# Moving h by groups of eight channels, and loading the composites once with a GpSimd copy to the other partitions

## The chip, the cores and the metric

One Trainium2 chip; the program runs on 8 cores, each with its own image of a batch of eight, and no core talks to another. The time is device microseconds of the slowest core. Engines are named as in the profile: PE is TensorE, DVE VectorE, ACT ScalarE, POOL GpSimd, SP SyncE, which issues all DMAs here.

## What is computed

```python
# x: 64 channels, 256 x 256 pixels a core; C = 256 inner channels; P = 8
x = conv1x1(x, w_in) + b_in                       # 64 -> 256 channels
xf = rfft2(patches of 8 x 8 of x) * fft_filter    # one filter per channel
x = irfft2(xf)                                    # back to pixels
x = conv7x7(x, w_dw, groups=C) + b_dw             # depthwise
x = gelu(x, approximate=False)
x = conv1x1(x, w_out) + b_out                     # 256 -> 64 channels
```

## The kernel before

The filter of a patch and the 7 x 7 convolution behind it are both linear in a channel, so the kernel makes one "composite" matrix per channel from them and applies that with matmuls. Products in fp32r are made exact enough by splitting each operand in a high part (the value rounded to fp32r) and a low part (the rest).

**Stage 1** (`conv_in_beside_composites`) computes h, the first convolution, strip by strip (16 strips of 16 rows of pixels), and between these matmuls the composites of all channels. h lies in SBUF as 128 partitions (the pixels of a block of 16 x 8) x 256 channels x 32 block columns. A finished strip is stored to the DRAM tensor `hidden` in eight pieces (`store`, L186); two buffers take turns, `h_first` and `h_last`. The last strip stays in SBUF, in `h_last`. The composites go to the DRAM tensor `composites`, four channels (a group, `GRP`) at a time, as 64 partitions x 14 rows x 4 channels x 14.

**Stage 2** (`composites_applied_then_conv_out`) runs over the 256 channels, 64 groups of four.

- SyncE loads h of a group (`load_h`, L516: 960 KB, 7,680 bytes a partition) into one of two slots, the composites of a group (`load_e`, L510: three DMAs, rows 0 to 13 on partitions 0 to 63, rows 8 to 21 on partitions 64 to 127, rows 16 to 21 on partitions 0 to 63 again) into one of three slots of `eraw`, and stores g (`store_g`: four DMAs into `direct`, which stays in SBUF, L524, and two into the DRAM tensor `gelu`, L529). Its order is written out by hand (L565 to L570): for each group k it loads h of k+2, the composites of k+4, stores g of k. `load_h` waits until VectorE has read the group that is in the slot; `load_e` until VectorE (`e_lo`) and GpSimd (`e_under`) have read theirs.
- GpSimd copies the strip that stayed in SBUF into the h slot (`put_last`, L711, 128 elements a partition), then makes the low part of the lower rows of the composites (L725, two subtractions, 64 partitions x 144 and 192 elements).
- ScalarE makes the high part of the composites (L659, two groups ahead) and two copies of h's high part to shifted places (L651), and applies gelu to the result (L682).
- VectorE makes h's high part with the bias (L768), in two of four channels a low part of the next group's composites (L736, 512 and 384 elements), h's low part (L776), and two copies to partitions 0 to 63 (L777, L781). Three slots (`V_SLOTS`) let it run up to three channels ahead of TensorE.
- TensorE makes 18 matmuls a channel (L616), and waits for each channel's copies, for `e_lo` and for `e_under` of the group.

**Stage 3** multiplies g by `w_out`, from `direct` (16 of the 128 pixels of a block, for both halves of the channels) and from `gelu`, and stores y. `direct` is one array over both halves: that of channels 128 to 255 is first written at channel 128.

Of the kernel before, what the change touches and what calls it, by code (L numbers as in the profile page):

```python
# [24 lines left out]
F32 = mybir.dt.float32  # L25
# [22 lines left out]
def wait(eng, sem, count):  # L48

    if count > 0:  # L50
        eng.wait_ge(sem, count)
# [18 lines left out]
def conv_in_beside_composites(nc, sems, x, w_in_t, filt_t, wdw_t, cos_c, tap_c, e_dram, h_dram, h_last):  # L70
# [10 lines left out]
    C = w_in_t.shape[1]  # L81
# [5 lines left out]
    BX = W // BLK_X  # L87
# [12 lines left out]
    E_SLOTS = 3  # L100
# [30 lines left out]
    with ExitStack() as ctx:  # L131
# [13 lines left out]
        hs = (h_first, h_last)  # L145
# [5 lines left out]
        raw_zero, high, mixed, w_split = n_.sem("raw_zero"), n_.sem("high"), n_.sem("mixed"), n_.sem("w_split")  # L151
# [21 lines left out]
        def _(sp):  # L173
# [28 lines left out]
            for kind, a in steps:  # L202
                if kind == "set":
                    u, m = divmod(a, SETS)
# [194 lines left out]
def composites_applied_then_conv_out(nc, sems, b_in_r, b_dw_r, e_dram, h_dram, h_last, w_out_t, b_out_c, g_dram, y):  # L399
# [7 lines left out]


    GROUPS, _, STORED, _, BX = h_dram.shape
    BY = STORED + 1  # L410
    C, D = w_out_t.shape
    W = y.shape[2]
    TY, TX = BY + 1, BX + 1
# [28 lines left out]
    with ExitStack() as ctx:  # L442
# [3 lines left out]
        w_parts = o.sbuf("w_parts", [128, KH, 2, D])  # L446
        bias = o.sbuf("bias", [D, 1])
        direct = o.sbuf("direct", [128, KH, DIRECT, TY - 1, TX])
        mem = ExitStack()
# [14 lines left out]

        yb = h_last[0:2 * D].rearrange("p c b -> p (c b)")[:, 0:(TY - 1) * W].rearrange("p (t w) -> p t w", w=W)
        ps = o.psum("ps", [128, BUFS, 2 * BANK])
        b_loaded = n.sem("b_loaded")
        e_loaded = [n.sem(f"e_loaded{i}") for i in range(E_SLOTS)]
        h_loaded, h_put = [n.sem(f"h_loaded{i}") for i in range(2)], n.sem("h_put")
        raw_zero, zero = n.sem("eraw_zero"), n.sem("zero")  # L470
        h_hi, h_lo = n.sem("h_hi"), n.sem("h_lo")

        lower_dve, lower_act = n.sem("lower_dve"), n.sem("lower_act")
        e_hi, e_lo, e_under = n.sem("e_hi"), n.sem("e_lo"), n.sem("e_under")
        mm_done, g_done = n.sem("mm_done"), n.sem("g_done")
# [13 lines left out]
        block = ctx.enter_context(nc.Block())  # L489

        def window(q):

            c0 = 1 if q % BLK_X < HALO else 0
            if q < DIRECT:
                return direct[:, :, q, :, c0:c0 + BX]
            i, l = divmod(q - DIRECT, LOAD)
            return graw[:, i % SLOTS, :, l, :, c0:c0 + BX]

        @block.sync
        def _(sp):  # L500
            def load_e(k):

                wait(sp, e_lo, 2 * (k - E_SLOTS + 1))
                wait(sp, e_under, 2 * (k - E_SLOTS + 1))
                row = GRP * SPREAD
                dst = eraw[:, k % E_SLOTS].rearrange("p r c x -> p (r c x)")

                for parts, r0, y0 in ((slice(0, 64), 0, 0), (slice(64, 128), PATCH, 0), (slice(0, 64), BLK_Y, PATCH)):
                    rows = SPREAD - y0
                    sp.dma_start(dst[parts, r0 * row:(r0 + rows) * row],  # L510
                                 e_dram[k][:, y0 * row:]).then_inc(e_loaded[k % E_SLOTS], DMA)

            def load_h(k):

                wait(sp, h_lo, GRP * (k - 1))
                sp.dma_start(h[:, k % 2, 0:STORED].rearrange("p y j b -> p (y j b)"),  # L516
                             h_dram[k].rearrange("p y j b -> p (y j b)")).then_inc(h_loaded[k % 2], DMA)

# [34 lines left out]

            load_h(0)
            for t, src in ((b_in, b_in_r), (b_dw, b_dw_r)):
# [89 lines left out]
        def _(act):  # L645
# [58 lines left out]
        @block.gpsimd  # L704
        def _(pool):
            def put_last(k):

                wait(pool, h_lo, GRP * (k - 1))

                wait(pool, e_under, 2 * (k - 1))  # L710
                nc.gpsimd.tensor_copy(h[:, k % 2, STORED], h_last[:, k * GRP:(k + 1) * GRP, :]).then_inc(h_put, 1)  # L711

            put_last(0)

            pool.wait_ge(zero, 13)
            for k in range(GROUPS):
                if k + 1 < GROUPS:
                    put_last(k + 1)
                pool.wait_ge(h_put, min(k + 2, GROUPS))

                pool.wait_ge(e_hi, 2 * (k + 1))
                for half, dx in ((slice(0, 64), 1), (slice(64, 128), 0)):
                    comp = eraw[half, k % E_SLOTS, BLK_Y:ROWS_R, :, REACH[dx]].rearrange("p r c x -> p c r x")
                    cols = comp.shape[3]
                    nc.gpsimd.tensor_tensor(real(elo_under[half, k % E_SLOTS, :, :, 0:cols]), comp,  # L725
                                            ehi[half, k % E_SLOTS, :, dx, BLK_Y:ROWS_R, 0:cols], ALU.subtract
                                            ).then_inc(e_under, 1)

        @block.vector
        def _(dve):  # L730
# [24 lines left out]
            for c in range(C):  # L755
                k, j = divmod(c, GRP)
                if j == 0:

                    dve.wait_ge(h_loaded[k % 2], DMA * (k // 2 + 1))
                    dve.wait_ge(h_put, k + 1)  # L760
                src = h[:, k % 2, :, j, :]
                inside = slice(PAD, PAD + BX)
# [35 lines left out]
def program(nc, x, w_in_t, b_in_r, filt_t, wdw_t, b_dw_r, w_out_t, b_out_c, cos_c, tap_c, y):  # L798
# [4 lines left out]
    e_dram = nc.dram_tensor("composites", [C // GRP, PATCH * PATCH, SPREAD * GRP * SPREAD], F32).ap()  # L803
    h_dram = nc.dram_tensor("hidden", [C // GRP, 128, BY - 1, GRP, BX], F32).ap()
    g_dram = nc.dram_tensor("gelu", [C, 128, BY * (BX + 1)], F32).ap()
# [61 lines left out]
```

## Time and profile before

| | us |
|---|---|
| median of 3 runs (1366.28 to 1381.23) | 1369.69 |
| the profiled run | 1363.37 |
| its slowest core, 7, first to last instruction | 1361.6 |
| its fastest core, 5 | 1343.5 |
| start of the first load of stage 2, core 7 | 403.33 |
| VectorE's starts of L768 in stage 2, core 7 | 413.3 to 1086.2 |

The profile is of one execution. Times within it are counted from the first instruction of a core. The clock is that which TensorE was granted, as a share of 2.4 GHz, in the mean over a stretch. A DMA share of 1 means that all 16 DMA engines have a packet under way all the time.

### The profile page before, as it was taken

How to read it: one execution, taken by the hardware profiler on the slowest of the kernel's cores; microseconds unless marked ns; L12 is line 12 of the kernel's file. 1: busy time of each engine (PE TensorE's matmuls, PEld its weight loads, DVE VectorE, ACT ScalarE, POOL GpSimd, SP SyncE). 2: the span in 40 equal slices, each digit the busy share in tenths (PEclk: the TensorE clock that was granted, in tenths of full speed). 3: DMA queues.
4: the chain of work that ended last, by engine and by line, in shares of the span. 5: the costliest groups of instructions: out<-in, count | busy, mean ns of one | idle time of the engine just before them, and what ended most of it. 6: DMA issues, size and time to landing. Idle time of an engine off the chain costs nothing.

```text
span 1361.6 us, 23444 instructions; the slowest of 8 cores (1343.5 to 1361.6 us)
## 1 busy us (share of the span) xinstructions
PE 1219.4 (90%) x8464; PEld 1089.8 (80%) x8464; DVE 1076.9 (79%) x1672; ACT 989.0 (73%) x1390; POOL 111.6 (8%) x197
## 2 busy tenths in 40 slices
PE   2999999999965999999989999989999978887776
PEld 2999999999965989898989999989999944433332
DVE  4657666676756989888989998988998969998887
ACT  2546555555635888878978887878888868887775
POOL 0000000000001111111112111111111100000000
PEclk9878887778876888788878887878887878998999
DMA  8499999899976988898989988889898679999994
GB/s 181 94 277 263 245 272 286 208 288 257 265 214 163 262 230 248 235 229 241 262 231 254 259 244 236 262 231 239 242 265 242 186 239 340 328 330 324 325 314 124
DMA packets 257240, 338.07 MB, mean 248 GB/s; under 512 B 14860, under 2 KB 199782, under 8 KB 250086
## 3 DMA queue, kind: packets, MB, share of 16 engines
q1 hardware_dynamic: 257126, 336.57, 88.6%
q8 instruction: 69, 1.13, 0.4%
q14 instruction: 45, 0.37, 0.1%
HBM read 174.77 MB, written 153.09 MB: 241 GB/s over the span
## 4 chain that ended last, share of the span: by engine, by line
DMA 29%; DVE 26%; PE 7%; issue 4%; ACT 3%; SPq 1%; ACTq 0%
DMA sp_h<-hidden 24%; DVE sp_lo L776 7%; DVE sp_hi L768 5%; DMA y<-h_last 5%; PE out_ps L616 4%; PE out_ps L631 3%; DVE sp_beside L777 3%; DVE sp_elo L736 3%; DVE h_last L795 3%; DVE out_graw L792 3%; DVE sp_low L781 3%; ACT out_ghi L699 2%; DMA sp_eraw<-composites 1%; DVE out_direct L792 1%; SPq L510 0%
## 5 line engine op out<-in xcount | busy, mean ns | idle before, releaser
L616 PE MATMUL out_ps<-sp_hi,sp_ehi 128*128 128x272 f32 (+1 forms) x1024 | 322.1, 315 | 48.9 <-DVE sp_low L781 48.9
L616 PE MATMUL out_ps<-sp_hi,sp_elo 128*128 128x272 f32 (+1 forms) x1024 | 316.9, 309 | 0.0
L616 PE MATMUL out_ps<-sp_lo,sp_ehi 128*128 128x272 f32 (+1 forms) x1024 | 316.6, 309 | 0.0
L616 PEld LDWEIGHTS out_ps<-sp_hi,sp_ehi 128*128 128x128 f32 x1024 | 224.7, 219 | 60.8 <-DVE sp_low L781 31.0
L651 ACT CAST sp_low<-sp_hi 64x512 fp32r<-64x512 f32 x256 | 164.5, 643 | 91.5 <-DVE sp_hi L768 85.8
L616 PE MATMUL out_ps<-sp_low,sp_ehi 128*48 128x238 f32 (+3 forms) x1024 | 227.6, 308 | 0.0
L616 PEld LDWEIGHTS out_ps<-sp_lo,sp_ehi 128*128 128x128 f32 x1024 | 227.1, 222 | 0.0
L616 PEld LDWEIGHTS out_ps<-sp_hi,sp_elo 128*128 128x128 f32 x1024 | 224.4, 219 | 0.0
L631 PE MATMUL out_ps<-out_ghi,out_w_parts 128*64 128x512 f32 x512 | 173.5, 422 | 50.6 <-DVE out_graw L792 41.6
L776 DVE SCALAR_TENSOR_TENSOR sp_lo<-sp_h,sp_b_in,sp_hi 128x512 fp32r<-128x512 f32 x256 | 192.2, 751 | 4.6
L682 ACT ACTIVATE sp_g<-out_ps,sp_b_dw 128x561 f32<-128x561 f32 x256 | 186.1, 727 | 8.9 <-PE out_ps L616 5.1
L768 DVE TENSOR_SCALAR sp_hi<-sp_h,sp_b_in 128x512 fp32r<-128x512 f32 x256 | 130.0, 508 | 68.0 <-DMA sp_h<-hidden 55.1
L238 PE MATMUL in_psx<-in_w_hi,in_xsplit 128*128 128x256 f32 x512 | 155.8, 330 | 22.5 <-DVE in_xsplit L354 15.5
L631 PEld LDWEIGHTS out_ps<-out_ghi,out_w_parts 128*64 128x64 f32 x512 | 65.2, 143 | 131.1 <-DVE out_graw L792 84.2
L651 ACT CAST sp_beside<-sp_hi 64x512 fp32r<-64x512 f32 x256 | 163.4, 638 | 0.0
L616 PE MATMUL out_ps<-sp_beside,sp_elo_under 128*48 128x238 f32 (+1 forms) x512 | 159.6, 312 | 0.0
L792 DVE TENSOR_TENSOR out_graw<-out_graw,out_ghi 128x1024 fp32r<-128x1024 f32 x112 | 136.3, 1227 | 23.6 <-ACT out_ghi L699 22.2
L239 PE MATMUL in_psx<-in_w_lo,in_xsplit 128*128 128x256 f32 x512 | 145.9, 310 | 0.0
L616 PEld LDWEIGHTS out_ps<-sp_low,sp_ehi 128*48 128x48 f32 x1024 | 139.0, 137 | 0.2
L238 PEld LDWEIGHTS in_psx<-in_w_hi,in_xsplit 128*128 128x128 f32 x512 | 115.5, 226 | 25.0 <-issue 17.9
L702 ACT ACTIVATE h_last<-out_ps,out_bias 64x512 f32<-64x512 f32 x64 | 82.3, 1286 | 51.4 <-PE out_ps L631 38.3
L239 PEld LDWEIGHTS in_psx<-in_w_lo,in_xsplit 128*128 128x128 f32 x512 | 116.1, 227 | 0.0
(68 smaller groups left out, 2037.3 us busy)
## 6 DMA issues: line engine op xcount, KB each, us to landing
sp_h<-hidden SPq DMA_DIRECT2D x64, 960.0 KB, 11.6
out_graw<-gelu SPq DMA_DIRECT2D x54, 1056.0 KB, 14.0
gelu<-sp_g SPq DMA_DIRECT2D x64, 726.0 KB
hidden<-in_h_first SPq DMA_DIRECT2D x64, 512.0 KB, 5.0
hidden<-h_last SPq DMA_DIRECT2D x56, 512.0 KB, 6.7
sp_eraw<-composites SPq DMA_DIRECT2D x128, 196.0 KB, 7.1
in_xs<-x SPq DMA_DIRECT2D x32, 512.0 KB, 8.5
y<-h_last SPq DMA_DIRECT2D x16, 1024.0 KB, 12.9
```

The lines of the kernel that those rows point to most:

```text
L238: pe.matmul(out, lhs, real(whi[:, :]), start=True, stop=False)
L239: mm = pe.matmul(out, lhs, real(wlo[:, :]), start=False, stop=True)
L616: mm = pe.matmul(bank[0:reached, r0 + dy - t0:r1 + dy - t0, 0:cols], real(e.rearrange("p y x -> p (y x)")), real(v[:, c % V_SLOTS, r0:r1, ...
L631: mm = pe.matmul(y_ps[0:D, q % NB].rearrange("p (t c) -> p t c", c=BX), real(w_parts[:, f, a]), real(v[:, f]), start=i == 0, stop=i == len ...
L651: done = act.copy(real(t[64:128, c % V_SLOTS, :, PAD:PAD + BX]), src)
L682: act.activation(g[:, k % 2, j], ps[:, c % BUFS, AT:AT + TY * TROW].rearrange("p (t c) -> p t c", c=TROW)[:, :, 0:TX], ACT.Gelu, bias=b_dw ...
L702: act.activation(dst, src, ACT.Identity, bias=bias[:, 0:1]).then_inc(y_out[0], 1)
L736: dve.tensor_tensor(real(elo[:, k % E_SLOTS, :, dx, :, 0:cols]), comp, ehi[:, k % E_SLOTS, :, dx, 0:BLK_Y, 0:cols], ALU.subtract).then_inc ...
L768: dve.tensor_scalar(real(big), src, in_bias, None, ALU.add).then_inc(h_hi, 1)
L776: dve.scalar_tensor_tensor(real(rest), src, in_bias, big, ALU.add, ALU.subtract).then_inc(h_lo, 1)
L777: dve.tensor_copy(real(beside[0:64, slot, :, 2 * PAD:2 * PAD + BX]), hi[64:128, slot, :, inside]).then_inc(lower_dve, 1)
L792: dve.tensor_tensor(real(window(q)), window(q), ghi[:, q % HI_SLOTS], ALU.subtract).then_inc(g_lo, 1)
```

## The change

- The DRAM tensor `hidden` is laid out in groups of eight channels: the stores of stage 1 write runs of 1,024 bytes where they wrote 512, and a load takes 1,920 KB, 15,360 bytes a partition, half as often.
- Stage 2 has three h slots of eight channels for the first 128 channels: one of its own, in the memory of the two old ones, and two in the part of `direct` that isn't written yet (`h_lent`). For the second 128 channels it has two: the first half of `h_last`, whose contents have been used by then (`in_last`), and its own. The first load is cut in two DMAs, so that VectorE can begin on four channels.
- A group's composites are loaded once, to partitions 64 to 127 (196 KB). GpSimd copies all 14 rows, and rows 16 to 21 once more, to partitions 0 to 63 (`copy_composites`, 784 and 336 elements a partition). ScalarE waits for these copies too.
- GpSimd's order becomes: the composites of groups 0 to 2; then for each group k `put_last` of the next eight channels if k is even, the two subtractions of group k, and the copies of the composites of group k+3.
- SyncE asks for h every second group: two loads ahead in the first half, one ahead in the second.

```diff
+HGRP = 8
-                sp.dma_start(h_view[u, :, c0 // GRP:c1 // GRP, :],
-                             hs[u % 2][:, c0:c1, :].rearrange("p (g j) b -> p g (j b)", j=GRP)
+                sp.dma_start(h_view[u, :, c0 // HGRP:c1 // HGRP, :],
+                             hs[u % 2][:, c0:c1, :].rearrange("p (g j) b -> p g (j b)", j=HGRP)
...
+        lent.sbuf("kept", [128, DIRECT, TY - 1, TX])
+        h_lent = lent.sbuf("h", [128, 2, BY, HGRP, BX])
-        h = n.sbuf("h", [128, 2, BY, GRP, BX])
+        h_own = n.sbuf("h", [128, BY, HGRP, BX])
+        h_slots = [(h_own[:], h_lent[:, 0], h_lent[:, 1])[k % H_SLOTS] for k in range(HALF)]
+        h_slots += [(in_last, h_own[:])[k % 2] for k in range(HALF, H_GROUPS)]
...
+        def free_from(k):
+            return HGRP * (k - H_SLOTS + 1 if k < HALF else k - 1)
...
-                for parts, r0, y0 in ((slice(0, 64), 0, 0), (slice(64, 128), PATCH, 0), (slice(0, 64), BLK_Y, PATCH)):
-                    rows = SPREAD - y0
-                    sp.dma_start(dst[parts, r0 * row:(r0 + rows) * row],
-                                 e_dram[k][:, y0 * row:]).then_inc(e_loaded[k % E_SLOTS], DMA)
+                dst = eraw[64:128, k % E_SLOTS].rearrange("p r c x -> p (r c x)")
+                sp.dma_start(dst[:, PATCH * row:(PATCH + SPREAD) * row], e_dram[k]).then_inc(e_loaded[k % E_SLOTS], DMA)
...
             def load_h(k):
-                wait(sp, h_lo, GRP * (k - 1))
+                if k == HALF:
+                    sp.wait_ge(h_put, HALF)
+                else:
+                    wait(sp, h_lo, free_from(k))
...
             for k in range(GROUPS):
-                if k + 2 < GROUPS:
-                    load_h(k + 2)
+                kh, odd = divmod(k, HGRP // GRP)
+                if not odd:
+                    if kh + 2 <= HALF:
+                        load_h(kh + 2)
+                    elif HALF < kh + 1 < H_GROUPS:
+                        load_h(kh + 1)
                 if k + E_SLOTS + 1 < GROUPS:
                     load_e(k + E_SLOTS + 1)
                 store_g(k)
...
-                act.wait_ge(e_loaded[k % E_SLOTS], 3 * DMA * (k // E_SLOTS + 1))
+                act.wait_ge(e_loaded[k % E_SLOTS], DMA * (k // E_SLOTS + 1))
+                act.wait_ge(e_copied, 2 * (k + 1))
...
+            def copy_composites(k):
+                pool.wait_ge(e_loaded[k % E_SLOTS], DMA * (k // E_SLOTS + 1))
+                for rows, src in ((slice(0, SPREAD), slice(PATCH, ROWS_R)), (slice(BLK_Y, ROWS_R), slice(BLK_Y, ROWS_R))):
+                    nc.gpsimd.tensor_copy(eraw[0:64, k % E_SLOTS, rows], eraw[64:128, k % E_SLOTS, src]
+                                          ).then_inc(e_copied, 1)
...
+                if k + E_SLOTS < GROUPS:
+                    pool.wait_ge(e_under, 2 * (k + 1))
+                    copy_composites(k + E_SLOTS)
+                    pool.wait_ge(e_copied, 2 * (k + E_SLOTS + 1))
```

## Rows read from the trace of the kernel before

**Rows 1.** The list of cores: span and mean granted TensorE clock.
```profile
core 0: 1347.7 us, clock 0.961
...
core 7: 1361.6 us, clock 0.825
```

**Rows 2.** Stretches of core 7: busy us by engine, clock, DMA share, GB/s.
```profile
200.00:300.00 100.00, 96.17 (x832) 94.97 (x831) 66.18 (x81) 57.45 (x83) 0.00 (x0) 0.79 1.00 261
700.00:800.00 100.00, 98.31 (x708) 96.55 (x707) 90.80 (x177) 87.20 (x138) 17.53 (x30) 0.80 0.90 246
1120.00:1200.00 80.00, 67.80 (x251) 33.15 (x248) 74.51 (x63) 66.20 (x63) 0.00 (x0) 0.90 0.99 330
```

**Rows 3.** The list of waits of core 7: total us, times, longest.
```profile
DVE sp_hi L768 <- DMA sp_h<-hidden: 55.1, 44, 4.0
PE out_ps L616 <- DVE sp_low L781: 48.9, 16, 26.1
...
DVE in_h_first L313 <- DMA hidden<-in_h_first: 23.9, 7, 5.1
```

**Rows 4.** Timeline of core 7 at the start of stage 2: start, us, instruction.
```profile
403.33 0.32 SPq L516 DMA_DIRECT2D sp_h<-hidden  x1
...
421.19 1.35 ACT L659 CAST sp_ehi<-sp_eraw 128x704 fp32r<-128x704 f32 x2 [3.04 <-DMA sp_eraw<-composites]
...
424.19 0.49 DVE L768 TENSOR_SCALAR sp_hi<-sp_h,sp_b_in 128x512 fp32r<-128x512 f32 x1
```

**Rows 5.** The tile sp_h on core 7: ns min/median/max, first and last start.
```profile
L768 DVE TENSOR_SCALAR sp_hi<-sp_h,sp_b_in x256: 487/489/867, 413.3 to 1086.2; 128x512 fp32r<-128x512 f32 x128
L776 DVE SCALAR_TENSOR_TENSOR sp_lo<-sp_h,sp_b_in,sp_hi x256: 739/752/951, 422.6 to 1086.7; 128x512 fp32r<-128x512 f32 x128
...
DMA to landing us min/median/max: 5.8/11.6/15.4
```

**Rows 6.** Timeline of core 7, VectorE alone, around one group's end.
```profile
1040.27 0.49 DVE L768 TENSOR_SCALAR sp_hi<-sp_h,sp_b_in 128x512 fp32r<-128x512 f32 x1 [3.38 <-DMA sp_h<-hidden]
1040.67 0.68 DVE L736 TENSOR_TENSOR sp_elo<-sp_eraw,sp_ehi 128x512 fp32r<-128x512 f32 x1
...
1042.40 0.42 DVE L781 CAST sp_low<-sp_lo 64x512 fp32r<-64x512 f32 x1
1042.85 0.49 DVE L768 TENSOR_SCALAR sp_hi<-sp_h,sp_b_in 128x512 fp32r<-128x512 f32 x1
...
1047.40 0.49 DVE L768 TENSOR_SCALAR sp_hi<-sp_h,sp_b_in 128x512 fp32r<-128x512 f32 x1
...
1049.05 0.51 DVE L781 CAST sp_low<-sp_lo 64x512 fp32r<-64x512 f32 x1
1049.59 0.61 DVE L768 TENSOR_SCALAR sp_hi<-sp_h,sp_b_in 128x512 fp32r<-128x512 f32 x1
1050.12 1.07 DVE L736 TENSOR_TENSOR sp_elo<-sp_eraw,sp_ehi 128x512 fp32r<-128x512 f32 x1
...
1052.68 0.49 DVE L768 TENSOR_SCALAR sp_hi<-sp_h,sp_b_in 128x512 fp32r<-128x512 f32 x1
```

**Rows 7.** DMA issues of core 7: count, KB each, median us to landing.
```profile
hidden<-in_h_first SPq DMA_DIRECT2D x64, 512.0 KB, 5.0
...
sp_eraw<-composites SPq DMA_DIRECT2D x128, 196.0 KB, 7.1
```

**Rows 8.** Timeline of core 7, VectorE and SyncE, in one group.
```profile
695.46 0.49 DVE L768 TENSOR_SCALAR sp_hi<-sp_h,sp_b_in 128x512 fp32r<-128x512 f32 x1 [2.63 <-DMA sp_h<-hidden]
...
701.07 1.09 SPq L529 DMA_DIRECT2D gelu<-sp_g  x2
```

**Rows 9.** Groups by form of core 7, GpSimd: count, busy us, mean ns.
```profile
L347 POOL MEMSET h_last<- 128x512 f32 x1 | 0.5, 524 | 0.3 <-POOLq L860 0.3
...
L860 POOL MEMSET const-float32-0.0<- 128x1 f32 x1 | 0.1, 98 | 0.2 <-issue 0.2
```

**Rows 10.** Waits of core 7's SyncE queue.
```profile
SPq L51 <- POOL sp_elo_under L725: 99.9, 61, 4.7
```

More of the change, by code:

```diff
@@ L399, in composites_applied_then_conv_out @@
 def composites_applied_then_conv_out(nc, sems, b_in_r, b_dw_r, e_dram, h_dram, h_last, w_out_t, b_out_c, g_dram, y):
-    GROUPS, _, STORED, _, BX = h_dram.shape
+    H_GROUPS, _, STORED, _, BX = h_dram.shape
     BY = STORED + 1
     C, D = w_out_t.shape
+    GROUPS = C // GRP
+    HALF = H_GROUPS // 2
+    H_SLOTS = 3
     W = y.shape[2]
@@ L447, in composites_applied_then_conv_out @@
         bias = o.sbuf("bias", [D, 1])
+        mem = ExitStack()
+        lent = Stage(nc, sems, mem, "lent")
+        lent.sbuf("kept", [128, DIRECT, TY - 1, TX])
+        h_lent = lent.sbuf("h", [128, 2, BY, HGRP, BX])
+        mem.close()
         direct = o.sbuf("direct", [128, KH, DIRECT, TY - 1, TX])
@@ L465, in composites_applied_then_conv_out @@
         yb = h_last[0:2 * D].rearrange("p c b -> p (c b)")[:, 0:(TY - 1) * W].rearrange("p (t w) -> p t w", w=W)
+        in_last = h_last[:, 0:C // 2, :].rearrange("p c b -> p (c b)").rearrange("p (y j b) -> p y j b",
+                                                                               j=HGRP, b=BX)
+        h_slots = [(h_own[:], h_lent[:, 0], h_lent[:, 1])[k % H_SLOTS] for k in range(HALF)]
+        h_slots += [(in_last, h_own[:])[k % 2] for k in range(HALF, H_GROUPS)]
         ps = o.psum("ps", [128, BUFS, 2 * BANK])
@@ L468, in composites_applied_then_conv_out @@
         e_loaded = [n.sem(f"e_loaded{i}") for i in range(E_SLOTS)]
-        h_loaded, h_put = [n.sem(f"h_loaded{i}") for i in range(2)], n.sem("h_put")
+        h_loaded = [n.sem(f"h_loaded{i}") for i in range(H_SLOTS)]
+        h_early, h_put = n.sem("h_early"), n.sem("h_put")
         raw_zero, zero = n.sem("eraw_zero"), n.sem("zero")
@@ L473, in composites_applied_then_conv_out @@
         lower_dve, lower_act = n.sem("lower_dve"), n.sem("lower_act")
+        e_copied = n.sem("e_copied")
         e_hi, e_lo, e_under = n.sem("e_hi"), n.sem("e_lo"), n.sem("e_under")
@@ L505, in load_e @@
                 row = GRP * SPREAD
-                dst = eraw[:, k % E_SLOTS].rearrange("p r c x -> p (r c x)")
-                for parts, r0, y0 in ((slice(0, 64), 0, 0), (slice(64, 128), PATCH, 0), (slice(0, 64), BLK_Y, PATCH)):
-                    rows = SPREAD - y0
-                    sp.dma_start(dst[parts, r0 * row:(r0 + rows) * row],
-                                 e_dram[k][:, y0 * row:]).then_inc(e_loaded[k % E_SLOTS], DMA)
-            def load_h(k):
-                wait(sp, h_lo, GRP * (k - 1))
-                sp.dma_start(h[:, k % 2, 0:STORED].rearrange("p y j b -> p (y j b)"),
-                             h_dram[k].rearrange("p y j b -> p (y j b)")).then_inc(h_loaded[k % 2], DMA)
+                dst = eraw[64:128, k % E_SLOTS].rearrange("p r c x -> p (r c x)")
+                sp.dma_start(dst[:, PATCH * row:(PATCH + SPREAD) * row], e_dram[k]).then_inc(e_loaded[k % E_SLOTS], DMA)
+            def load_h(k):
+                if k == HALF:
+                    sp.wait_ge(h_put, HALF)
+                else:
+                    wait(sp, h_lo, free_from(k))
+                sp.dma_start(h_slots[k][:, 0:STORED].rearrange("p y j b -> p (y j b)"),
+                             h_dram[k].rearrange("p y j b -> p (y j b)")).then_inc(h_loaded[k % H_SLOTS], DMA)
             def store_g(k):
@@ L552, in store_y @@
                              ).then_inc(y_stored[r % 2], DMA)
-            load_h(0)
+            for j in range(0, HGRP, GRP):
+                sp.dma_start(h_slots[0][:, 0:STORED, j:j + GRP].rearrange("p y j b -> p y (j b)"),
+                             h_dram[0][:, :, j:j + GRP].rearrange("p y j b -> p y (j b)")
+                             ).then_inc(h_loaded[0] if j else h_early, DMA)
             for t, src in ((b_in, b_in_r), (b_dw, b_dw_r)):
@@ L706, in put_last @@
             def put_last(k):
-                wait(pool, h_lo, GRP * (k - 1))
-                wait(pool, e_under, 2 * (k - 1))
-                nc.gpsimd.tensor_copy(h[:, k % 2, STORED], h_last[:, k * GRP:(k + 1) * GRP, :]).then_inc(h_put, 1)
-            put_last(0)
+                wait(pool, h_lo, free_from(k))
+                nc.gpsimd.tensor_copy(h_slots[k][:, STORED], h_last[:, k * HGRP:(k + 1) * HGRP, :]).then_inc(h_put, 1)
+            def copy_composites(k):
[3 more added lines that the diff above has]
+                                          ).then_inc(e_copied, 1)
+            put_last(0)
+            pool.wait_ge(h_put, 1)
+            pool.wait_ge(raw_zero, 2)
+            for k in range(E_SLOTS):
+                copy_composites(k)
+            pool.wait_ge(e_copied, 2 * E_SLOTS)
             pool.wait_ge(zero, 13)
             for k in range(GROUPS):
-                if k + 1 < GROUPS:
-                    put_last(k + 1)
-                pool.wait_ge(h_put, min(k + 2, GROUPS))
+                if k % (HGRP // GRP) == 0 and k // (HGRP // GRP) + 1 < H_GROUPS:
+                    put_last(k // (HGRP // GRP) + 1)
+                    pool.wait_ge(h_put, k // (HGRP // GRP) + 2)
                 pool.wait_ge(e_hi, 2 * (k + 1))
@@ L756, in _ @@
                 k, j = divmod(c, GRP)
[L757 to L761, printed above, removed]
+                kh, jh = divmod(c, HGRP)
+                if c == 0:
+                    dve.wait_ge(h_early, DMA)
+                    dve.wait_ge(h_put, 1)
+                elif c == GRP:
+                    dve.wait_ge(h_loaded[0], DMA)
+                elif jh == 0:
+                    dve.wait_ge(h_loaded[kh % H_SLOTS], DMA * (kh // H_SLOTS + 1))
+                    dve.wait_ge(h_put, kh + 1)
+                src = h_slots[kh][:, :, jh, :]
                 inside = slice(PAD, PAD + BX)
```

2 lines of the change are left out of this document (1 added, 1 removed).

## The prediction, made before the changed kernel ran

> **What bounds the kernel now.** First the list of cores: of the profiled run's 1363.4 us core 7, the slowest, spans 1361.6; core 0 spans 1347.7, with a mean granted TensorE clock of 0.96 (of 2.4 GHz) against 0.82 [rows 1]. So a much slower TensorE costs one per cent, and something else sets most of the time. Next the stretches of core 7: convolution in and composites up to 403 us, the composite matmuls ("stage 2") from 424 to 1094, the last product up to the end. In stage 1 TensorE is busy 96% and the DMA engines read 1.00; in stage 2 TensorE reads 98%, VectorE 91%, DMA 0.90; in stage 3 DMA reads 0.99 [rows 2]. Three things are near their limit in stage 2, so the shares don't decide. The waits do: VectorE, which leads the chain of each channel, stops 44 times for h, 55.1 us in all, and TensorE then waits 48.9 us for VectorE's last copy [rows 3].
>
> The pace of stage 2 is read from the starts of L768, the first VectorE instruction of a channel. Channel 1 starts at 424.19 [rows 4], channel 255 at 1086.2 [rows 5]: 662.0 us for 254 channels, 63.5 groups of four, or 10.43 us a group. What VectorE needs without a wait is read from the starts around one group [rows 6]: 1040.27, 1042.85, 1047.40 and 1049.59 give 2.58 for channel 0 of a group, 4.55 for the next two, 2.19 for the last, 9.32 together. In 2.19 lie 0.09 us that GpSimd's small copy (L711) costs: L781 there takes 0.51, and 0.42 in the channel at 1042.40. So 9.23 is VectorE alone. The next channel 0, for which h was there in time, takes 3.09 instead of 2.58: L736 lasts 1.07 for 0.68 and L768 0.61 for 0.49, while GpSimd runs its two subtractions (L725). That is 0.51. **VectorE's own group with GpSimd's present work is 9.83 us; the other 0.60 of the 10.43 is the wait for h, part of which hides GpSimd.** TensorE's bound on this core: 98.31 us busy for 708 matmuls, 18 a channel, is 2.50 us a channel or 10.0 a group [rows 2].
>
> **What the change does, part by part.**
>
> *Stores of h in runs of 1,024 bytes instead of 512 (stage 1).* Bytes and number of DMAs stay, the pieces halve. VectorE waited 23.9 us for such stores, in 7 places [rows 3]. But TensorE of core 7 idles only 3.8 of the 100 us shown [rows 2], so of 300 us some 11 at most can come back, and a few more from the first 100: bounds 0 and -14. A store of 512 KB lands 5.0 us after its issue [rows 7]; I take a fifth less for each of 7 waits, -5. Cores at full clock gain more, but they aren't the slowest.
>
> *Start of stage 2.* From the first issue at 403.33 to the second channel at 424.19 are 21 us; the composites of group 1 are what ends the wait, ScalarE takes them at 421.19 [rows 4]. The change puts two h loads of double size ahead of them (+1,920 KB) and takes 560 KB of composites away (two groups, 476 to 196 each): +1.36 MB at the 246 GB/s of stage 2 [rows 2] is 5.5 us. Two GpSimd copies come between landing and ScalarE, about 1 us. I take +6; bounds +3 and +10.
>
> *h by eights.* 32 loads of 1,920 KB instead of 64 of 960. Three slots in the first half: load kh+2 is issued when SyncE comes to group 2kh, 14 or so channels ahead of its use (some 35 us) for a load whose half lands in 11.6 us [rows 5, 7]. That wait goes. In the second half there are two slots, and load kh+1 is issued at group 2kh only after SyncE's gelu stores of the group before, which end at 702.16 where VectorE had begun its next group at 695.46 [rows 8]: 6.7 us late. Eight channels later VectorE wants it: at the pace forecast below (21.5 us) that leaves 14.8 us. The load: 11.6 plus the second 960 KB at 246 GB/s, 3.9, less up to 1.1 for the 280 KB of composites that are gone: 14.4 to 15.5. It just about fits. The last load landed after 15.4 at the worst [rows 5], so some will be late: 15 loads by about 0.3 us, +5 with what SyncE's later start adds; bounds 0 and +30 (2 us each).
>
> *Composites loaded once.* One DMA of 196 KB instead of three (196, 196, 84). That lowers the DMA load by 280 KB of some 2,490 a group (960 + 476 + 1,056 of g, the sizes of the code), and of it nothing is on VectorE's path once h is in time.
>
> *GpSimd's new copies.* Per group one of 64 x 784 elements (14 rows of 56) and one of 64 x 336. No row shows them. Bounds per group for what they cost VectorE: below, GpSimd's small copy costs it 0.09 whatever its length, so 0.18; above, the two subtractions cost 0.51 for 144 + 192 elements, 1.5 ns each, so 1.7 us for 1,120. The nearest rows are a copy (0.09 for 128 elements, 0.7 ns each) and GpSimd's fill, (524 - 98) ns for 511 elements, 0.83 ns each [rows 9]: 0.8 to 0.93. I take 0.9. Until now much of GpSimd's work fell into VectorE's wait for h, since both begin where a group ends (the same L736 takes 0.68 after a wait and 1.07 without [rows 6]). That cover is gone with the wait.
>
> The Trainium skill (SBUF — State Buffer, Who interferes with whom) says why: GpSimd has only VectorE's second pair of ports, a VectorE copy or tensor_scalar in its fast mode, or any with two SBUF inputs, and a GpSimd instruction that reads exclude each other, and the second to issue waits for the whole of the first. The longer L736, L768 and L781 agree; by the rule L776, with two inputs, is blocked as well.
>
> From the rows alone that last point is open: L776's median of 752 ns stands at its minimum of 739, so hardly one was held up so far [rows 5]. If L776 isn't held up, its 0.75 of every 2.3 us hides a third of the copies, 0.6 is left, and the change comes out even.
>
> *Sum for VectorE in stage 2:* 9.23 + 0.51 (subtractions, now always in its way) + 0.1 (L711, double size, every second group) + 0.9 = 10.74 a group, above TensorE's 10.0. Against 10.43, times 63.5: +20 us. Bounds: 10.02 gives -26, 11.54 gives +70.
>
> *Together:* -5 + 6 + 20 + 5 = +26 on the profile's own 1363.4, 1389. That run is 6 us under the median of 1369.7 (runs from 1366 to 1381); I take 1390.
>
> **Another wait to watch.** GpSimd now waits in order for the landing of group k+3's composites before it subtracts for group k+1, and SyncE issues the load for k+4 only after that subtraction (it waited 99.9 us for L725 already [rows 10]). Landing, copies, subtraction, next landing form a ring. Over two groups: one landing behind the 1,920 KB of h, about 15, one on an emptier queue, about 4 (composites land in 7.1 now [rows 7]), and twice about 3.5 for GpSimd: 26 against 21.5. It still closes, since a load issued up to 5 us late lands no later behind h. The subtraction of group k is then done some 18.5 us after SyncE's turn for k-2, and TensorE wants it at about 19. What queues behind the waiting GpSimd is TensorE's elo_under; what queues behind SyncE are the gelu stores and, in the second half, h.
>
> **The rivals.**
> - *The stall was the bound, the copies are cheap* (faster). For it: VectorE's stops for h are the largest wait on the path. The group is then TensorE's 10.0: -27, total -5 + 6 - 27 + 0 = -26, 1337. It needs copies below some 0.2 us; the change is faster at all in stage 2 only while they cost VectorE less than 10.43 - 9.84 = 0.59. The rates above say 0.8. Chance 0.18.
> - *Even.* The copies cost 0.45 to 0.65 (some fall beside L776 or a late h), or stage 1 gives back its 14. 1360 to 1380. Chance 0.2.
> - *The ring or the late h loads of the second half bind* (slower still). 2 us per eight channels in the second half, +30, or in both halves, +60: 1420 to 1450. Against it: both sums close, if by under a microsecond. Chance 0.15.
> - *The forecast*, VectorE bound by GpSimd's copies, 1380 to 1415: 0.47.
>
> The Trainium skill (GPSIMD Engine Reference, 3.1 Elementwise) has a one-input loop at 1.03 cycles of 1.2 GHz an element; as an estimate that is 0.96 us for 1,120 elements and +23 for stage 2 instead of +20.
>
> **Numbers.** 1390. Half of *even* and the better end of the ring's case lie inside 1350 to 1425; outside stay the rest of the cheap-copies case and the far end of the ring, 2 in 10. The likeliest case alone is 1380 to 1415. A measurement can tell about 1%, 14 us. Slower by over 1% (above 1383): most of the forecast and all of the ring's case, 0.55; within 1%: 0.25; faster: 0.2.
>
> **What would show it.** The wait of L768 for h near zero in the first half; copies of about 0.8 and 0.45 us on GpSimd, twice a group; L736, L776, L768 with means far above 0.68, 0.75, 0.49; starts of L768 10.7 us a group apart; TensorE idle a little in each channel, on VectorE's copies; stage 2 starting 6 us later against stage 1's end. If the means stay as they are and a group takes 10.0, the port step is wrong. If TensorE waits for GpSimd's L725, or L768 still for h in the second half, the ring or the late load is what binds.

## The result and the profile after

| | before | after |
|---|---|---|
| median, us | 1367.99 (4 runs, 1360.99 to 1381.23) | 1471.14 (4 runs, 1466.87 to 1478.32) |
| the profiled run, its slowest core, us | 1363.37, core 7: 1361.6 | 1478.32, core 3: 1476.5 |
| start of the first load of stage 2 | 403.33 | 403.86 |
| TensorE's composite matmuls, first to last | 669.3 | 771.8 |
| a group of four channels, VectorE's starts | 10.43 | 12.19 in the first half, 12.17 in the second |

The changed kernel takes 1.0778 times as long (95% interval 1.0706 to 1.085); this ratio, as all that follow, leaves out runs in a slower state, in which one die's cores take longer at a lower clock, and so it isn't quite the quotient of the two medians. Of the 115 us between the two slowest cores, 102.5 are stage 2 (771.8 against 669.3) and 7 its start (27.5 us from the end of stage 1 to the first composite matmul, 20.8 before). Stage 1 of these two cores ends 0.5 us apart, and 5 us are in stage 3.

The list of cores of the changed kernel:

```profile
core 3: 1476.5 us, clock 0.806
...
core 7: 1465.2 us, clock 0.928
```

The clock again decides next to nothing: core 7, at 0.928, is only 0.8% ahead of core 3. In the stretches of core 3 (busy us of TensorE, its loads, VectorE, ScalarE and GpSimd; clock; DMA share; GB/s) stage 2 now has no engine near its limit:

```profile
200.00:300.00 100.00, 96.05 (x833) 94.84 (x832) 66.17 (x82) 56.77 (x82) 0.00 (x0) 0.79 0.98 260
...
700.00:800.00 100.00, 87.43 (x593) 84.58 (x593) 81.61 (x148) 73.01 (x114) 25.85 (x36) 0.76 0.69 185
```

Against [rows 2] TensorE falls from 98.31 to 87.43, VectorE from 90.80 to 81.61, the DMA share from 0.90 to 0.69. When all of them get slack at once, that points to a chain of short steps between them. The waits of core 3 (total us, times, longest) show where it runs:

```profile
POOL sp_eraw L742 <- DMA sp_eraw<-composites: 547.9, 63, 16.3
...
PE out_ps L643 <- POOL sp_elo_under L762: 77.6, 27, 5.0
DVE sp_hi L814 <- PE out_ps L643: 72.6, 56, 6.1
...
DVE sp_hi L814 <- DMA sp_h<-hidden: 19.1, 7, 3.9
```

and SyncE's own queue:

```profile
SPq L52 <- POOL sp_elo_under L762: 428.8, 60, 15.5
```

GpSimd stands 547.9 us waiting for composites, TensorE then waits for GpSimd's subtraction L762, VectorE for TensorE, and SyncE waits 428.8 us for the same subtraction, against 99.9 in [rows 10]. The chain that ended last names the ring as well:

```profile
DMA sp_eraw<-composites 31%; POOL sp_elo_under L762 5%; PE out_ps L643 4%; PE out_ps L658 3%; DMA y<-h_last 3%; POOL sp_eraw L742 3%; DVE out_graw L838 3%; DVE h_last L841 3%; ACT out_ghi L727 2%; DVE sp_lo L822 1%; DVE sp_hi L814 1%; DVE sp_beside L823 1%; DVE sp_low L827 1%; DVE out_direct L838 1%; DVE sp_elo L777 1%
```

Two turns of it, read side by side. GpSimd on core 3 (start, us, instruction, idle before it and what ended that):

```profile
706.74 1.48 POOL L742 COPY sp_eraw<-sp_eraw 64x784 f32<-64x784 f32 x2 [8.38 <-DMA sp_eraw<-composites]
708.30 1.28 POOL L762 TENSOR_TENSOR sp_elo_under<-sp_eraw,sp_ehi 64x144 fp32r<-64x144 f32 x2
717.62 1.74 POOL L742 COPY sp_eraw<-sp_eraw 64x784 f32<-64x784 f32 x2 [8.04 <-DMA sp_eraw<-composites]
719.42 0.74 POOL L736 COPY lent_h<-h_last 128x256 f32<-128x256 f32 x1
720.24 1.27 POOL L762 TENSOR_TENSOR sp_elo_under<-sp_eraw,sp_ehi 64x144 fp32r<-64x144 f32 x2
728.53 1.53 POOL L742 COPY sp_eraw<-sp_eraw 64x784 f32<-64x784 f32 x2 [7.02 <-DMA sp_eraw<-composites]
730.14 1.28 POOL L762 TENSOR_TENSOR sp_elo_under<-sp_eraw,sp_ehi 64x144 fp32r<-64x144 f32 x2
```

and SyncE in the same stretch:

```profile
702.54 0.98 SPq L536 DMA_DIRECT2D lent_h<-hidden  x1
709.65 0.49 SPq L528 DMA_DIRECT2D sp_eraw<-composites  x1
710.19 2.76 SPq L544 DMA_DIRECT2D out_direct<-sp_g  x4
...
721.59 0.49 SPq L528 DMA_DIRECT2D sp_eraw<-composites  x1
722.12 2.43 SPq L544 DMA_DIRECT2D out_direct<-sp_g  x4
...
731.49 0.49 SPq L528 DMA_DIRECT2D sp_eraw<-composites  x1
```

Subtraction over at 709.58, load issued at 709.65, landed and copied from 717.62, subtraction over at 721.51, load issued at 721.59, copied from 728.53, subtraction over at 731.42, load at 731.49. The ring has no slack anywhere: each step starts as the one before it ends. In the mean over 46 groups (10 to 55) of core 3: from the issue of a composite load to the start of its copy 9.94 us in even groups (behind an h load that was issued 6.7 us earlier in the median) and 7.31 in odd ones; copies 1.72; from their end to the end of the subtraction 1.79; from there to the next issue 0.08. That is 8.63 + 1.72 + 1.79 + 0.08 = 12.2 us a group, which is the pace. The page's median for the landing is 8.0:

```profile
sp_eraw<-composites SPq DMA_DIRECT2D x64, 196.0 KB, 8.0
```

### The profile page after: what moved, and what is told of

Same layout as the page of the kernel before. It is cut to its first block, busy times and chain, and to the rows that moved or that the text cites. A ratio compares the mean times of both kernels' runs of the same rounds, so it can differ in the third digit from the quotient of the medians.

```text
span 1476.5 us, 23384 instructions; the slowest of 8 cores (1446.8 to 1476.5 us)
## 1 busy us (share of the span) xinstructions
PE 1248.7 (85%) x8464; PEld 1116.3 (76%) x8464; DVE 1130.5 (77%) x1672; ACT 991.1 (67%) x1390; POOL 211.6 (14%) x293
## 4 chain that ended last, share of the span: by engine, by line
DMA 35%; DVE 10%; POOL 9%; PE 8%; issue 8%; ACT 2%; SPq 1%; POOLq 0%; ACTq 0%
DMA sp_eraw<-composites 31%; POOL sp_elo_under L762 5%; PE out_ps L643 4%; PE out_ps L658 3%; DMA y<-h_last 3%; POOL sp_eraw L742 3%; DVE out_graw L838 3%; DVE h_last L841 3%; ACT out_ghi L727 2%; DVE sp_lo L822 1%; DVE sp_hi L814 1%; DVE sp_beside L823 1%; DVE sp_low L827 1%; DVE out_direct L838 1%; DVE sp_elo L777 1%
## 5 line engine op out<-in xcount | busy, mean ns | idle before, releaser
L643 PE MATMUL out_ps<-sp_hi,sp_ehi 128*128 128x272 f32 (+1 forms) x1024 | 333.4, 326 | 123.7 <-POOL sp_elo_under L762 77.6
L643 PEld LDWEIGHTS out_ps<-sp_hi,sp_ehi 128*128 128x128 f32 x1024 | 234.6, 229 | 138.2 <-issue 108.2
L643 PE MATMUL out_ps<-sp_lo,sp_ehi 128*128 128x272 f32 (+1 forms) x1024 | 326.5, 319 | 0.0
L643 PE MATMUL out_ps<-sp_hi,sp_elo 128*128 128x272 f32 (+1 forms) x1024 | 326.0, 318 | 0.0
L643 PEld LDWEIGHTS out_ps<-sp_lo,sp_ehi 128*128 128x128 f32 x1024 | 237.3, 232 | 0.0
L643 PE MATMUL out_ps<-sp_low,sp_ehi 128*48 128x238 f32 (+3 forms) x1024 | 235.7, 316 | 0.0
L643 PEld LDWEIGHTS out_ps<-sp_hi,sp_elo 128*128 128x128 f32 x1024 | 234.2, 229 | 0.0
L742 POOL COPY sp_eraw<-sp_eraw 64x784 f32<-64x784 f32 (+1 forms) x128 | 108.1, 872 | 547.9 <-DMA sp_eraw<-composites 547.9
L823 DVE CAST sp_beside<-sp_hi 64x512 fp32r<-64x512 f32 x256 | 128.4, 502 | 8.0
L827 DVE CAST sp_low<-sp_lo 64x512 fp32r<-64x512 f32 x256 | 124.6, 487 | 0.0
## 6 DMA issues: line engine op xcount, KB each, us to landing
lent_h<-hidden SPq DMA_DIRECT2D x10, 1920.0 KB, 14.8
```

The source lines that it names most:

```text
L643: mm = pe.matmul(bank[0:reached, r0 + dy - t0:r1 + dy - t0, 0:cols], real(e.rearrange("p y x -> p (y x)")), real(v[:, c % V_SLOTS, r0:r1, ...
L742: nc.gpsimd.tensor_copy(eraw[0:64, k % E_SLOTS, rows], eraw[64:128, k % E_SLOTS, src]).then_inc(e_copied, 1)
L823: dve.tensor_copy(real(beside[0:64, slot, :, 2 * PAD:2 * PAD + BX]), hi[64:128, slot, :, inside]).then_inc(lower_dve, 1)
L827: dve.tensor_copy(real(low[0:64, slot, :, inside]), lo[64:128, slot, :, inside]).then_inc(lower_dve, 1)
```

## The experiments

The theories: A, the ring just told. B, VectorE held up by GpSimd's copies. C, the late h loads of the second half. Ratios are to the kernel before on the same chip (its medians there were 1362.72, 1362.74 and 1364.71); "group" is VectorE's time for four channels in each half, in the profile. "Lengthening" is what VectorE's instructions of stage 2 last beyond the same instruction left alone (489 ns for the first of a channel, 751, 423, 421, and 684 or 552 for elo), summed: 22 us in the kernel before on core 7, 0.34 a group, and 75 us, 1.18 a group, in the changed one.

| kernel | median, us | ratio (95%) | group, us |
|---|---|---|---|
| e1, subtract before the wait | 1397.47 | 1.0246 (1.0214 to 1.0279) | 10.48 / 11.8 |
| e2, h by eights alone | 1383.14 | 1.0127 (1.0079 to 1.0175) | 10.2 / 11.5 |
| e3, composites alone | 1426.48 | 1.0439 (1.0393 to 1.0486) | 11.5 / 11.6 |
| e4, copies of one row | 1438.43 | 1.0547 (1.0509 to 1.0586) | 11.8 / 11.8 |
| e10, the wait alone, in before | 1466.46 | 1.0754 (1.0713 to 1.0796) | 12.3 / 12.4 |
| e5, e1 with h asked for earlier | 1360.47 | 0.9986 (0.9956 to 1.0015) | 10.5 / 10.5 |
| e6, e2 with h asked for earlier | 1338.08 | 0.984 (0.9782 to 0.9899) | 10.1 / 10.2 |
| e12, e5 with the copies twice | 1403.73 | 1.0282 (1.0232 to 1.0331) | 11.2 / 11.15 |
| e11, e3 with e1's order | 1374.02 | 1.0065 (1.0038 to 1.0091) | 10.85 / 10.8 |
| e8, e5 with another start | 1353.20 | 0.9921 (0.9888 to 0.9955) | 10.5 / 10.4 |
| e7, e6 with another start | 1331.23 | 0.9784 (0.9721 to 0.9848) | 10.1 / 10.2 |
| e13, e7, composites ahead of h | 1334.78 | 0.9777 (0.9734 to 0.9819) | 10.3 / 10.1 |

**e1: cut the ring.** GpSimd does all the work of the changed kernel, but subtracts for group k+1 before it waits for the landing of k+3. (`subtract(k)` holds the two subtractions that stood in the loop ahead of these lines; `put_last` comes behind the subtractions of group k now.)

```diff
+            subtract(0)
             for k in range(GROUPS):
...
+                if k + 1 < GROUPS:
+                    subtract(k + 1)
                 if k + E_SLOTS < GROUPS:
-                    pool.wait_ge(e_under, 2 * (k + 1))
+                    pool.wait_ge(e_under, 2 * (k + 2))
                     copy_composites(k + E_SLOTS)
```

> All of the change is kept; only GpSimd's order differs: it subtracts for group k+1 before it waits for and copies the composites of group k+3, so the load of group k+4 no longer waits for the landing of group k+3. Theory A, the ring (landing 8.7 us + GpSimd 3.4 us = 12.1 us a group, as L814's starts show in the changed kernel): the ring is cut, a group falls to what VectorE needs with GpSimd's copies in its way, 9.23 + 1.2 = 10.4 us (1.2 is the lengthening of VectorE's means in the changed kernel over the undisturbed ones, summed over a group), and the time to about 1370. GpSimd's wait for composites shrinks and TensorE's wait for L762 disappears. Theory B, the ports alone (the copies hold VectorE so long that a group takes 12): the order changes nothing, 1465 to 1475. Theory C, the large h loads come late: stays above 1430, VectorE waits for h.

The first half falls from 12.2 to 10.48 a group, though copies and subtractions are all there and VectorE's lengthening is 78 us, as large as in the changed kernel (75). TensorE no longer waits for the subtraction at all. The loads land even later than in the changed kernel, and it costs nothing, as GpSimd's wait (304.0 us still) now has nothing behind it that anyone wants soon:

```profile
sp_eraw<-composites SPq DMA_DIRECT2D x64, 196.0 KB, 12.2
```

The second half stays at 11.8, and there VectorE (core 4) waits for h:

```profile
DVE sp_hi L819 <- DMA sp_h<-hidden: 22.9, 8, 4.7
DVE sp_hi L819 <- DMA h_last<-hidden: 20.4, 7, 5.8
```

15 waits, 43.3 us, one for each load of the second half behind its first. So A is right for the larger part, and C, hidden so far by the slow ring, is real: the time is 27 us above the 1370 expected of A.

**e10: the ring alone.** The kernel before, with its three composite loads and no copies, and one wait more:

```diff
                                             ).then_inc(e_under, 1)
+                if k + E_SLOTS < GROUPS:
+                    pool.wait_ge(e_loaded[k % E_SLOTS], 3 * DMA * (k // E_SLOTS + 2))
```

> The kernel before, all loads as they were, no copies; one wait is added: after its subtractions for group k GpSimd waits until the composites of group k+3 have landed. Ring theory: landing of 8 to 10 us plus GpSimd's 1.9 us (L711 and L725) and no cover: 10.5 to 11.5 us a group, 1375 to 1430. If the ring is a matter only of the large h loads or of the copies, nothing changes, 1363.

1.0754 against 1.0778 for the whole change: a wait that brings no work with it costs as much as everything. That the two are so near each other is chance, as the terms below are others than the changed kernel's. GpSimd on core 3 of that run:

```profile
701.33 0.43 POOL L711 COPY sp_h<-h_last 128x128 f32<-128x128 f32 x1 [9.74 <-DMA sp_eraw<-composites]
701.84 1.28 POOL L725 TENSOR_TENSOR sp_elo_under<-sp_eraw,sp_ehi 64x144 fp32r<-64x144 f32 x2
712.82 0.54 POOL L711 COPY sp_h<-h_last 128x128 f32<-128x128 f32 x1 [9.70 <-DMA sp_eraw<-composites]
713.44 1.62 POOL L725 TENSOR_TENSOR sp_elo_under<-sp_eraw,sp_ehi 64x144 fp32r<-64x144 f32 x2
```

Here 9.7 us of idle time end with a landing, and 1.8 to 2.2 go to the rest. In the mean over the same 46 groups: from the issue of the first of the three loads to the landing of the last 10.40 us, from there to the end of the subtraction 1.98, to the next issue 0.07, together 12.45. The changed kernel has 8.63 and 3.51 for the first two: one load lands sooner than three, and the copies are there. Why the expectation fell short: it took 8 to 10 us for the landing. VectorE also waits longer for h in this run (109.6 us against 55.1), as SyncE comes to those loads only behind the composite loads that the ring holds back; how much of the loss is due to that wasn't measured apart.

**e2: h by eights alone.** Composites by three loads as before, no copies (the composite part of the diff taken back).

> Only the first half of the change: h by eight channels with its slots and stores, the composites loaded by three DMAs as before, no copies on GpSimd. Theory A (ring): no ring is left, no wait for h either; a group takes TensorE's 10.0 us, VectorE 9.83, and the time is about 1340 (1325 to 1355), faster than before. Theory B: the same, as its cause is gone too. Theory C (large h loads late): 1400 or more, with VectorE waiting for h in the second half above all.

The first half is at 10.2, near the 10.0 that the expectation took for TensorE, the second at 11.5, with 60.7 us of waits for h in 15 places (core 3):

```profile
DVE sp_hi L802 <- DMA sp_h<-hidden: 34.9, 8, 6.0
...
DVE sp_hi L802 <- DMA h_last<-hidden: 25.8, 7, 4.2
```

Late h loads need no copy and no ring: C is a cost of its own, and in the changed kernel, whose groups are slower, only 34 us of such waits are seen (19.1 and 14.6).

**e3: composites alone.** h by fours, composites by one load, copies, in the changed kernel's order.

> Only the second half of the change: h by four channels as before, composites loaded once and copied by GpSimd, in the order of the changed kernel. Theory A: the ring is whole, each composite load comes behind a 960 KB load of h: about 12 us a group, 1450 to 1480. Theory B: 10.4 plus the wait for h, 1390 to 1420. Theory C: about as before, 1370.

11.5 to 11.65 a group, between A and B's numbers. The ring's terms, of core 2: landing 7.7 in every group (each has its own h load of 960 KB), copies 1.80, subtraction 2.01, issue 0.07: 11.55. A is right in kind; the turn is 0.6 shorter than that of the changed kernel. The landings are what is shorter (7.7 against a mean of 8.63), and no load of 1,920 KB is ahead of every second one here.

**e4: copies of one row.** The landing is waited for, but only one row of 14 and one of 6 is copied:

```diff
-for rows, src in ((slice(0, SPREAD), slice(PATCH, ROWS_R)), (slice(BLK_Y, ROWS_R), slice(BLK_Y, ROWS_R))):
+for rows, src in ((slice(0, 1), slice(PATCH, PATCH + 1)), (slice(BLK_Y, BLK_Y + 1), slice(BLK_Y, BLK_Y + 1))):
```

> The changed kernel with GpSimd's copies cut from 14 and 6 rows to one row each (the composites on the lower 64 partitions stay zero but for these rows, so the result is not the reference's; a memset of VectorE at the start is about 3.5 us longer for it). The wait for the landing and the order stay. Theory A: the ring is shorter by the two copies' data only, 1.7 us of spacing down to about 0.6: about 11.0 us a group, 1400. Theory B: VectorE is free of the long holds, 9.9 us, TensorE's 10.0 decides, about 1345. Theory C: no change, 1470.

B falls as the main cause: VectorE's lengthening drops to 34 us (0.53 a group instead of 1.18), and yet the ratio only falls from 1.0778 to 1.0547. A's number was missed too. The turn lost the 0.9 us of the copies and got a part back in the landing: 11.63 and 6.56, mean 9.10 against 8.63, with 0.81 + 1.79 + 0.08 makes 11.8. A ring through a shared queue isn't a sum of fixed terms.

**e5: e1, and in the second half the h load issued in the middle of the odd group's stores** instead of after them all.

```diff
 for j in ...:                       # the stores of g, in store_g(k)
+    if j == 2 and k % 2 and HALF < (k + 1) // 2 + 1 < H_GROUPS:
+        load_h((k + 1) // 2 + 1)
...
-                    elif HALF < kh + 1 < H_GROUPS:
-                        load_h(kh + 1)
```

> e1 with one step moved: in the second half SyncE asks for the next eight channels of h after the first two of the odd group's four stores into direct, ahead of the last two and of the gelu stores, where e1 asked after all of them. Late-load theory (e1's second half, 11.7 us a group against 10.5 in the first, is the h load of 15.3 us to landing asked for too late: VectorE waits 2 to 3 us for each of 15): 4 to 5 us earlier is enough, the second half falls to 10.5, and the time from 1397 to about 1358. Rival, the memory of the second half (h in the two last slots, direct's second half being written) makes the transfers themselves slower: the landing gets longer and the second half stays above 11.3, 1390.

Met to 3 us. No wait for h is left, both halves run at 10.5, and VectorE of core 0 is busy 97% of a stretch with TensorE at 94% and its clock full:

```profile
700.00:800.00 100.00, 93.81 (x682) 85.94 (x681) 96.95 (x171) 83.89 (x133) 32.23 (x45) 1.00 0.67 199
```

That is the state which the prediction described: VectorE bound, by 9.23 alone plus a lengthening of 79 us, 1.24 a group, sum 10.47 against 10.46 to 10.49 read. e1 less e5 prices C at 37 us.

The edit did more than ask for h 4.6 us earlier (7.7 us after VectorE began on the eight channels before in e1, 3.0 in e5, medians of 15). The loads of the second half also land sooner. In e1, then in e5:

```profile
h_last<-hidden SPq DMA_DIRECT2D x8, 1920.0 KB, 15.2
```

```profile
h_last<-hidden SPq DMA_DIRECT2D x8, 1920.0 KB, 9.6
```

In e1 the load is issued right behind the stores of g into `gelu` (the last of them 0.4 us before it), in e5 ahead of them. Over the eight cores the medians of the second half are 14.5 to 15.7 in e1 and 9.2 to 11.5 in e5. The 37 us are the price of both together.

**e6: the same edit on e2.**

> e2 with the same step moved. Late-load theory: the second half falls from 11.45 to the first half's 10.1 us a group, the time from 1383 to about 1342, faster than the kernel before (1363 on that chip). Rival (slower transfers in the second half): above 1370.

1.6% faster than before (0.984), and met to 4 us. e5 less e6 prices the one-load composites with their copies: +22 us.

**e12: e5 with each pair of copies made twice.**

> e5 with each group's two copies made twice (the second time with the same data). The price of the copies to VectorE measured by itself: e5's 10.46 us a group is 9.23 of VectorE and 1.23 of lengthening, of which the kernel with h by eights and no copies (e6) has 0.57. If VectorE is the bound and is held for the copies' data, the lengthening grows by another 0.7 and the group to 11.15: +44 us, 1404. If GpSimd's own time were the bound (3.5 + 1.7 us, still under 10) or the copies cost nothing: 1360.

43 us for 64 more pairs, 0.68 us a pair, and the lengthening goes from 1.24 to 1.93 a group, 0.7 too: VectorE was the bound of e5, and the copies are paid in its time. GpSimd's copies by form (count; busy us, mean ns; idle before):

```profile
L743 POOL COPY sp_eraw<-sp_eraw 64x784 f32<-64x784 f32 x128 | 126.7, 990 | 190.3 <-DMA sp_eraw<-composites 184.6
L743 POOL COPY sp_eraw<-sp_eraw 64x336 f32<-64x336 f32 x128 | 93.0, 727 | 0.0
```

**e11: e3 with e1's order.**

> e3 (composites loaded once and copied, h by fours as before) with e1's order on GpSimd. Ring theory: of e3's 11.55 us a group the ring goes; what is left is the two h slots' own cycle, two groups in landing (11.6) + VectorE's group (9.23 + 1.2): 11.0 a group, 1395 to 1400. If e3's loss was the ring alone, with VectorE's longer instructions hidden in its wait for h: 10.5, 1365. If the order doesn't matter there: 1426 as e3.

Between the two expectations: 10.8 a group, h late again by 12 to 23 us a core, lengthening 76 us. Taking the ring out of the composites-only kernel gives 52 us back, from 1.0439 to 1.0065.

**e7 and e8: another start.** e6 and e5 with the first loads in the order of need: four channels of h, the biases, the composites of groups 0 to 2, and only then the rest of h and the next eight.

```diff
+first_h(0)                          # four channels; then the biases, as before
...
-load_e(0)
+for k in range(E_SLOTS):
+    load_e(k)
+first_h(GRP)                        # the other four
 load_h(1)
-for k in range(1, E_SLOTS + 1):
-    load_e(k)
+load_e(E_SLOTS)
```

> e6 with the loads at the start of stage 2 in another order: four channels of h, the biases, the composites of groups 0 to 2, and only then the other four channels, h of the next eight and the composites of group 3. In e1 and e2 stage 2 began 27 to 31 us after stage 1's end, before 19 to 21. If the 1,920 KB more of h ahead of the composites are the cause, the start falls back to about 20 and the time is 8 us under e6. If it is the 512-byte pieces of the cut first load or GpSimd's work at the start, it stays at 27 or more and equal to e6.

> e5 (all of the change, subtraction ahead of the wait, h asked for earlier in the second half) with e7's order of the first loads (four channels of h, biases, composites 0 to 2, then the rest of h). e7 gained 7 us by it over e6. Expected 1353, 7 under e5's 1360, and 10.46 us a group as in e5. If GpSimd's copies of groups 0 to 2 are what the start waits for, no gain: 1360.

Both medians fall by 7 us, at the start of stage 2 (from its first load to the first composite matmul), which takes 18 to 24 us over all cores instead of 25 to 34. So what the big loads had lengthened there is given back, and e8, which is the whole change with its ring cut, its h loads asked for earlier and this start, is 0.8% faster than the kernel before. The fastest kernels are e7 and, no different from it, e13 below, 2.2% faster than before: h by eights, no GpSimd copies.

**e13: in e7's first half the composite load issued ahead of the h load.**

> e7 with the composites of group k+4 asked for ahead of h in the first half, instead of behind 1,920 KB of it. In e7 a group takes 10.1 to 10.3 us in the first half, though VectorE needs 9.8 and TensorE 9.4 at full clock; VectorE waits some 20 us for TensorE, ScalarE up to 53 for stores of g to land. If late composites are the cause: first half 9.9, 1322. If it is the stores of g behind h: no change, 1331.

No change (0.9777 against 0.9784). Late composites aren't e7's next limit. ScalarE has a wait for the stores of g there that was 0.3 us in the kernel before; whether it is the limit wasn't tried:

```profile
ACT sp_g L716 <- DMA gelu<-sp_g: 52.8, 29, 4.0
```

A fourth composite slot, which might also loosen the ring, wasn't tried.

## Why the prediction was wrong, step by step

It said 1390, and slower; it is 1471, outside 1350 to 1425. The sign was right for another reason than the one forecast, which is luck: with the ring cut and h asked for earlier, the change with all its copies is no slower than the kernel before (e5, 0.9986). Against the profiled run (1478 for 1389) 89 us were missed: 77.5 in stage 2 (forecast +25, measured +102.5), 5.5 in stage 1, 1 at the start of stage 2, 5 in stage 3.

- **The step that failed is the ring sum** under "Another wait to watch". Over two groups it put 15 less the 5 us that a load may be issued late, 4 for the landing "on an emptier queue", and twice 3.5 for GpSimd: 21, against a pace of 21.5. Measured: 9.94, 7.31, and twice 1.72 + 1.79 + 0.08: 24.4. The first term came out right (10 against 9.94), by two errors that cancel, as the load is issued not 5 but 6.7 us behind h and lands 16 to 17 us after h's issue, not 15. GpSimd's was right (3.5 against 3.51). The odd landing was taken at 4 and measured 7.31. Nothing in the rows was nearer to 4 than [rows 7], whose median for just this load is 7.1: with it the sum is 24.1, a group 12.05, and the forecast about +103 us for stage 2. The queue isn't empty there: the stores of g, 1,056 KB, go out around the load, as SyncE's timeline above shows. With 24.4 for 21 the ring is longer than VectorE's 21.5 and sets the pace, where the prediction let it close.
- The sum for VectorE, 10.74 a group, was therefore never in play in the changed kernel: the ring asks 12.2, and VectorE idles.
- The rival that came true was priced too low: "2 us per eight channels", +30 or +60. The measured turns give 3.5 us per eight channels (2 x 12.2 less 2 x 10.43), in both halves.
- **The port step was right in kind, 20% too large.** Forecast 0.51 + 0.1 + 0.9 = 1.51 a group; measured 1.18 to 1.24, the copies 0.7 of it (e12) where 0.9 was taken. So VectorE's group, where it is the bound, is 10.47 (e5) and not 10.74, next to nothing above the 10.43 before: most of the forecast's +20 us for stage 2 wouldn't have come. The prediction's break-even price of 0.59 for the copies is borne out nearly: e5, at 0.7 and with both stalls gone, takes 670.0 us for stage 2, against 669.3 before. By the timeline of VectorE on core 3, the instruction that the rows left open is held up as well: L822 (before, L776), with two inputs, takes 0.96 beside GpSimd's subtraction (708.30 to 709.58) and 0.75 alone. Over the stage its lengthening adds up to 18 of the 75 us; in the kernel before it was nothing.

```profile
706.94 0.95 DVE L823 CAST sp_beside<-sp_hi 64x512 fp32r<-64x512 f32 x1
707.81 0.69 DVE L827 CAST sp_low<-sp_lo 64x512 fp32r<-64x512 f32 x1
708.53 0.60 DVE L814 TENSOR_SCALAR sp_hi<-lent_h,sp_b_in 128x512 fp32r<-128x512 f32 x1
709.17 0.96 DVE L822 SCALAR_TENSOR_TENSOR sp_lo<-lent_h,sp_b_in,sp_hi 128x512 fp32r<-128x512 f32 x1
...
712.61 0.42 DVE L823 CAST sp_beside<-sp_hi 64x512 fp32r<-64x512 f32 x1
```

  The copies of 0.42 us take 0.95 and 0.69 while GpSimd copies from 706.74 to 708.22. By the Trainium skill (SBUF — State Buffer, Who interferes with whom) a copy of VectorE in its fast mode, or an instruction of it with two SBUF inputs, and a GpSimd instruction that reads SBUF hold each other up, and these rows agree.
- **Late h loads of the second half:** forecast +5, 15 loads by 0.3 us. e1 less e5: 37 us, 15 loads by 2.5. The landing was forecast at 14.4 to 15.5 and has medians of 14.8 to 15.4 in the changed kernel and e1 (16.0 to 16.7 in e2). The mis-sized term was the time left for it: at e1's pace eight channels take 20.96 us, and SyncE issues the load 7.7 us (median of 15) after VectorE began on the eight before, not 6.7; 13.3 us are left where 14.8 were taken. In e5 the issue comes after 3.0, and the landing takes 9.8 (median of 15).
- **Start of stage 2:** forecast +6, measured +7 on core 3 (20.8 to 27.5), and e7 and e8 give 7 back by order alone. e2, which has no GpSimd copies, starts as late (27 to 32 us over its cores), so it is the large h loads, as forecast.
- **Stores in stage 1:** forecast -5. The cores whose clock was near 0.95 in stage 1 issue the first load of stage 2 at 382.7 to 388.4 instead of 384.4 to 393.7; the two cores of each run that were near 0.8 don't gain (401.2 and 403.3 before, 401.6 and 403.9 after). As the slowest core of the profiled run is one of these, nothing of it is seen in its time.
- **The wait for h:** gone in the first half, as forecast; the waits for h in e1 and e2 are all for loads of the second half.

## What to carry to other kernels

Before a wait is added to an engine that works in order, draw the loop that it closes (landing, this engine's work, the other queue's wait on it, next landing) and put into each turn the landing that the profile shows for that very load beside its traffic, not the one it would have on an empty queue; then move whatever doesn't need the landing ahead of the wait. Here the order of a few lines was worth some 73 us (1.0778 to 1.0246). A large transfer is worth its own question of when it is asked for: h by eights lost 45 us until its load was issued in the middle of the stores, where it also lands some 5 us sooner than behind them. What one engine's work costs another through the shared memory, 0.7 us here, shows in the time only once such loops are cut.

## What the runs showed of the hardware

- The landing of a 196 KB load has a median of 7.1 us in the kernel before, 8.0 in the changed one and 12.2 in e1, though the DMA share of 700 to 800 us fell from 0.90 to 0.69 and 0.65: the mean load of the queues doesn't tell how long one load takes to land.
- A 1,920 KB load of h takes 15.2 us in the median right behind the stores of g (e1) and 9.6 ahead of them (e5).
- When e4 took 0.9 us out of GpSimd's part of the ring, the landing behind the h load grew from 9.94 to 11.63 us (and the other shrank from 7.31 to 6.56).
- A pair of GpSimd copies of 64 x 784 and 64 x 336 elements lasts 1.0 and 0.7 us on GpSimd and costs VectorE 0.7 us, 0.6 ns for each of 1,120 elements, not its whole 1.7.
